# Attention with per-chunk experts: two constants and one formula in the planner that orders the TensorE's work

## What was changed

Two estimates of the planner change; no instruction of the kernel is written differently, and every unit, score and piece stays in the program. `in_row_tiles` is true for the first piece of weighing after a score or a unit, and false for a piece directly behind another. Before, a first piece of 256 columns is charged 100 + 130 + 427 = 657 ns and a following one 130 + 427 = 557 ns; after, 657 ns and 427 ns. The charge for the mask of a diagonal unit goes from 300 ns to 210 ns.

```diff
@@ class Weights
-    mask = 300
+    mask = 210
     weigh_switch = 100
     weigh_start = 130
@@ Plan.run
                 whole = width[step]
                 pieces = 2 if whole > 2 * P else 1
-                piece = W.weigh_switch * in_row_tiles + W.weigh_start + 4 * W.score_column * whole / pieces
+                piece = (W.weigh_switch + W.weigh_start) * in_row_tiles + 4 * W.score_column * whole / pieces
```

## The computation

```python
scores = jnp.einsum('bhqd,bhkd->bhqk', q, k) * scale
scores = jnp.where(causal, scores, jnp.float32(-jnp.inf))
weights = jax.nn.softmax(scores, axis=-1)
out = jnp.einsum('bhqk,bhkd->bhqd', weights, v)
...
x = x + attention(xn) @ w_out + ffn(xn)
```

## Baseline

| what | value |
|---|---|
| median of three runs | 1630.97 us (1625.84 to 1634.05) |
| the profiled execution's own time | 1633.17 us |
| its span in the trace | 1631.4 us |
| TensorE matmul busy | 1515.6 us, 93% |
| VectorE busy | 1394.4 us, 85% |
| ScalarE busy | 1220.8 us, 75% |
| GpSimd busy | 102.2 us, 6% |
| granted TensorE clock, mean | 0.969 |

### Its profile

The page is one execution under the profiler, slowest core; times in us unless marked ns, Lnnn a source line. Parts: engine busy times, 40 slices in busy tenths (PEclk is TensorE's granted clock), DMA queues, the critical chain, the costliest instruction groups (busy, mean ns, idle before and its releaser), DMA issues.

```text
span 1631.4 us, 35911 instructions
## 1 busy us (share of the span) xinstructions
PE 1515.6 (93%) x14514; PEld 529.4 (32%) x14514; DVE 1394.4 (85%) x1733; ACT 1220.8 (75%) x2448; POOL 102.2 (6%) x165
## 2 busy tenths in 40 slices
PE   5999888889898999999899999999999999999997
PEld 3556422223232232232233323233333323232333
DVE  6533578989999999999999999999899898989773
ACT  4440145758687887888798989989898888888775
POOL 0000020100000000000000000000000000001112
PEclk9999757989999999999999999999999999999999
DMA  4887200000000000000000000000100101010000
GB/s 131 186 187 189 95 11 7 10 6 7 6 7 1 7 7 1 7 7 1 6 1 7 2 7 2 6 7 2 32 3 5 32 7 32 2 32 2 28 27 28
DMA packets 49966, 46.64 MB, mean 29 GB/s; under 512 B 7558, under 2 KB 49416, under 8 KB 49800
## 3 DMA queue, kind: packets, MB, share of 16 engines
q1 hardware_dynamic: 48570, 43.21, 10.4%
q10 hardware_dynamic: 1234, 1.13, 0.2%
HBM read 27.28 MB, written 16.78 MB: 27 GB/s over the span
## 4 chain that ended last, share of the span: by engine, by line
PE 60%; DVE 21%; ACT 5%; issue 2%; POOL 0%; POOLq 0%; ACTq 0%
PE acc L944 26%; DVE maxes L1018 20%; PE s L927 15%; PE s L904 15%; ACT probs L983 5%; PE s L908 3%; PE s L917 2%; DVE mrows L1050 1%; DVE o_t L1056 0%; DVE negmax L1039 0%; DVE mparts L1045 0%; DVE mparts L1044 0%; POOL probs L1001 0%; DVE l_rec L1060 0%; DVE on L1069 0%
## 5 line engine op out<-in xcount | busy, mean ns | idle before, releaser
L983 ACT ACTIVATE probs<-s 128x512 f32<-128x512 f32 (+3 forms) x2304 | 1164.7, 559 | 268.0 <-PE s L927 230.4
L1018 DVE TENSOR_REDUCE maxes<-s 128x2 f32<-128x1024 f32 (+3 forms) x1152 | 1219.3, 1120 | 66.9 <-PE s L908 52.7
L944 PE MATMUL acc<-probs,v_sb 128*17 128x256 f32 (+2 forms) x8704 | 661.5, 384 | 0.8 <-DVE o_t L1056 0.5
L904 PE MATMUL s<-k_st,q_st 48*128 48x512 f16 (+3 forms) x2304 | 436.5, 374 | 41.9 <-DVE maxes L1018 35.3
L927 PE MATMUL s<-q_st,k_st 50*128 50x512 f16 (+3 forms) x2304 | 435.3, 371 | 43.1 <-ACT probs L983 39.3
L904 PEld LDWEIGHTS s<-k_st,q_st 48*128 48x128 f16 x2304 | 125.0, 93 | 437.0 <-issue 431.5
L944 PEld LDWEIGHTS acc<-probs,v_sb 128*17 128x17 f32 x8704 | 154.3, 96 | 261.9 <-issue 224.0
L927 PEld LDWEIGHTS s<-q_st,k_st 50*128 50x128 f16 x2304 | 111.9, 93 | 249.1 <-ACT probs L983 184.8
L1001 POOL TENSOR_SCALAR_AFFINE_SELECT probs<-probs 128x512 f32<-128x512 f32 x128 | 81.4, 636 | 823.0 <-ACT probs L983 823.0
L908 PE MATMUL s<-mask,ident_b 128*128 128x128 bf16 x512 | 77.1, 235 | 0.0
L754 PE MATMUL qk_ps<-xnT,wqkv 128*128 128x512 f32 x128 | 63.6, 651 | 6.3 <-DVE stage L691 6.3
(11 more groups left out here) (80 smaller groups left out, 329.7 us busy)
## 6 DMA issues: line engine op xcount, KB each, us to landing
x_sb<-in_x SPq DMA_DIRECT2D x16, 512.0 KB, 4.5
qk_parts<-stage SPq DMA_DIRECT2D x32, 256.0 KB, 3.4
k_st<-qk_parts SPq DMA_DIRECT2D x48, 128.0 KB, 5.2
q_st<-qk_parts SPq DMA_DIRECT2D x192, 32.0 KB
rest_scratch<-x_sb SPq DMA_DIRECT2D x8, 512.0 KB, 3.0
rest<-rest_scratch SPq DMA_DIRECT2D x8, 512.0 KB, 4.0
out<-rest SPq DMA_DIRECT2D x32, 128.0 KB, 1.7
q_st<-mrows SPq DMA_DIRECT2D x64, 4.0 KB
```

The source lines that it names most:

```text
L904: last = mm(s1[:, slot + par, 0:n], q_at(SK, par, m, r, t * P, P), k_at(SK, par, 2 * g + r, at, n), start=True, stop=kc is not None)
L944: last = mm(acc[32 * j:32 * j + VW, a:b], v_sb[:, kc * NT + i, g * J + j, :], probs[:, mu % PROBS, j, a:b], start=(pos == 0 and a == q0), ...
L983: nc.scalar.activation(probs[:, mu % PROBS, j, q0:CH], s2[:, e % SCORE_BANKS, q0:CH], ACT.Exp, scale=scale).then_inc(exp_done, 1)
L1018: v.tensor_reduce(out=dst, in_=s1[:, slot:slot + 2, 0:n], axis=AX.X, op=ALU.max).then_inc(s1_read, 1)
```

## Timing with the edit

Change in run time: +0.46%.

The changed kernel takes 1637.64 us, the median of nine runs (1636.18 to 1649.14), against 1632.01 us for the kernel before in nine runs beside it. The ratio on record is 1.0046 with a 95% interval of 1.0029 to 1.0063, so the change costs 4.7 to 10.3 us (0.0029 and 0.0063 of 1632); the two medians alone are 5.6 us apart. The profiled execution took 1636.41 us, with a span of 1634.7 us.

The account below looks back on a forecast made before the run. The prediction took VectorE as the bound in the middle of the attention and TensorE late, roughly from 1000 us on. A late gain of 8.5 us from joined pairs gave 1631 - 9 = 1622 us, range 1604 to 1640.

Parts of the forecast that it names:

- gain nothing against VectorE's bound, and may hold back a unit: Middle of the attention, VectorE busy 195.89 of 200 us: joined pairs there save no time and may delay a unit; unpriced.
- 40 to 60 new pairs late in the run, 50 x 0.17 = 8.5 us: Late stages, TensorE the bound: 40 to 60 more joined pairs of weighing pieces, saving 0.17 us each, 8.5 us in all.
- The compulsory weighing decides, not the charge: Steady pattern of score, unit, single piece: weighing that must be done sets the order, limiting new joined pairs to 40 to 60.
- The understated mask as the way to a slower kernel, 1639 us: Around the diagonals: 256 units undercharged 0.09 us each, 23 us drift; a third becoming waiting, without pairs gained, gives 1639 us.

## Review

### Why the prediction was wrong

The forecast was 1622 us, a gain; measured were 1637.64 us, a loss of 0.46% (0.29 to 0.63%). The range reached to 1640, but the direction was wrong.

Some words first. The attention is 32 items (a chunk of queries and a group of heads each). TensorE makes units, whose row maxima VectorE reads for the next item, scores, whose exponentials ScalarE takes, and pieces of weighing, which give neither of them anything to read. A joined pair is two pieces directly behind one another.

- **The main cause.** With the cheaper charge the planner puts second pieces of weighing ahead of units in the first half of the items, where VectorE is the busiest engine and the next item waits for it. In five items (6, 8, 10, 12 and 14) VectorE then gets its units late and hands over the next item's maxima later, and the items are 1.94, 2.71, 1.80, 1.51 and 1.50 us longer: 9.46 us, where the whole stretch from item 6 on lost 10.5 us net. In item 14 it runs dry four times for 0.24 to 0.36 us where it had no gap before. That the charge of the second piece makes this loss, and in the first half, is shown: with that charge alone the kernel took 1638.49 us and lost the same in the same items; with the old charges in the first half and the new ones in the second it took 1633.77 us, a ratio of 1.0008 (0.9999 to 1.0018), and each of these items was within 0.01 us of before. That VectorE passes the delay on is read from the traces: item 15 begins 4.21 us after VectorE's last act for it in every kernel. Which feature of the new order counts most is not settled: with the joined pairs of these items taken apart in steps 7 to 12 the five items still lost 6.79 us and the kernel took 1639.85 us; with units moved ahead of weighing they lost 11.6 us, as VectorE then ran dry elsewhere.
- **The step that failed: joined pairs in the middle "gain nothing against VectorE's bound, and may hold back a unit".** The mechanism was named and priced at nothing. The reordering that joins them was the largest term, 9.46 us: a pair keeps TensorE for 0.99 us, in which no unit is made, and in item 14 the next unit then came 0.24 us or more after VectorE had run dry. The busy shares said that TensorE's saving could not help there; with VectorE at 195.89 of 200 us they also said that there was little slack for a late unit.
- **"40 to 60 new pairs late in the run, 50 x 0.17 = 8.5 us" of gain.** This term failed too. The order has 13 more joined pairs in the late half (66 against 53), and items 17 to 25 became 1.5 us longer, not shorter. The measured prices hold: a pair takes 0.99 us against 2 x 0.56, a saving of 0.13; that it is more, as the 0.17 assumed, no run shows. The count was a guess, and the saving is returned as waiting: from item 6 on, at full clock in both traces, TensorE was 4.8 us less busy (32 more pairs at 0.13 us would be 4.2), while its idle time rose from 67.4 to 82.7 us. With the mask's charge alone there were 107 joined pairs in the late half, and items 17 to 27 took 15.6 us longer. The Trainium skill's page "TensorEngine Tiling (Array Packing)", under Key Properties, says that changing the tiling mode drains TensorE. The saving of 0.13 us for a joined pair agrees with that, though no run here shows the drain itself.
- **"The compulsory weighing decides, not the charge" in the steady pattern.** True of the long stretches, which keep one piece, one unit and one score; but in the five items the charge decides at steps 8, 9, 10 and 12, and what is lost there stays lost to the item's end.
- **The understated mask as the way to a slower kernel, 1639 us.** That this number lies near the measured 1637.64 us is luck. With the mask's charge alone the kernel does take 1640.11 us (1.0054), but it loses late in the run and with 54 more joined pairs there, where the prediction had none gained. The five items that lost in the whole change are 1.9 us shorter with it. In the whole change the mask's late loss is not there: each charge re-plans the order, and 0.45% and 0.54% for the two halves gave 0.46% together.
- **A more truthful charge is not a better order.** The new charge of 427 ns for the second piece meets the trace (0.43 us). The planner's own length fell from 1461 to 1447 us, while the chip's time rose: part of that fall is the lower price itself, so the length before and the length after are not in the same coin.

What stays open: the five items and items 17 to 25 lost 11 us, and the medians differ by 5.6 us (the interval reaches 10.3 us). In the two traces 7.2 us came back before item 6. The last section shows that one order takes times up to 6 us apart there, so these traces do not show that the new order gave it back.

### What to carry to other kernels

Where one engine feeds two, as here, ask of a saving on the feeder whether the consumer that sets the stage is still fed as evenly: in this kernel 4.8 us less work on TensorE went with 10.5 us more time. Price what the consumer's slots can bridge (here two units) against the longest stretch that the feeder spends on other work. A busy total also moves with the clock: compare it only over stretches with the same granted clock. After changing a cost in a scheduler, compare orders and per-stage milestones, not the scheduler's own total, which moves with the price. When two edits are both re-planning, test each alone: their effects need not add, and can lie in different stages.

### What the runs showed of the hardware that was not expected

The granted TensorE clock early in the attention differs from run to run and is worth as much as the change. These are the windows of items 0 to 5, from the first exponential of item 0 to that of item 6, in four traces. First the two with the order of before: the kernel before, and the kernel with old charges in the first half.

```profile
200.14:356.55 156.41, 138.48 (x1170) 38.45 (x1172) 134.03 (x172) 88.73 (x192) 18.35 (x29) 0.77 0.03 9
```

```profile
198.97:351.66 152.69, 133.57 (x1170) 38.00 (x1172) 133.94 (x172) 88.74 (x193) 18.29 (x29) 0.81 0.03 9
```

Then two with the order of the changed kernel there: the changed kernel, and the one with units moved ahead of weighing from item 6 on.

```profile
199.01:349.31 150.30, 130.32 (x1170) 38.02 (x1172) 133.85 (x172) 88.65 (x193) 18.30 (x29) 0.83 0.03 9
```

```profile
194.96:351.21 156.25, 135.84 (x1170) 37.84 (x1172) 134.23 (x172) 88.67 (x192) 18.31 (x29) 0.79 0.03 9
```

The clock is a mean of stretches at 1.2 and at 2.4 GHz (0.77 to 0.83 of full speed). The same 1170 matmuls of one order took 156.41 and 152.69 us, and of the other 150.30 and 156.25, so two traces of one order lie up to 6 us apart. From item 6 on the clock is nearly full in all four traces. The mean granted clock of the whole runs was 0.974 in the median of nine changed runs and 0.970 in that of 17 of the kernel before, so some of the five items' loss may have been given back by the clock; that is argued, not shown. The Trainium skill's page "TensorE: Matmul & The Clock Gate", Part 1, says that the clock is at half unless TensorE's activity releases it, and that the moment varies between runs. The different clocks for one order agree with the second point.
